# Attention of a fused two-layer kernel: row scores ahead of their head, one mask, another split of the subtractions, half projections

**Trace summary.** How to read it: one execution, slowest core, us unless ns; L and a number is a source line. 1 busy time by engine, 2 the same in 40 slices (tenths; PEclk the granted TensorE clock), 3 DMA queues, 4 the chain that set the end, 5 groups by cost and what they waited for, 6 DMA issues and landing times.

```text
span 2243.0 us, 27366 instructions
## 1 busy us (share of the span) xinstructions
PE 1808.7 (81%) x8596; PEld 1379.2 (61%) x8596; DVE 1533.7 (68%) x2838; ACT 996.5 (44%) x2113; POOL 1057.9 (47%) x1699
## 2 busy tenths in 40 slices
PE   6868788888866888878876878888887687978897
PEld 4657565566755666656665765665576475656666
DVE  4597866665668867666458886666555887766745
ACT  1303365565322345656331336556722043665643
POOL 0151366675133147667315127677722413766741
PEclk9989899999988889999988889999998898999999
DMA  5400433331410134332150043343141005333304
GB/s 223 178 1 1 113 102 97 90 88 33 169 49 1 49 98 108 91 95 67 30 202 1 1 113 90 78 109 89 35 174 54 1 1 146 90 95 81 85 25 188
DMA packets 92203, 187.26 MB, mean 83 GB/s; under 512 B 29119, under 2 KB 44287, under 8 KB 88326
## 3 DMA queue, kind: packets, MB, share of 16 engines
q1 hardware_dynamic: 84742, 171.66, 26.3%
q10 hardware_dynamic: 7296, 13.63, 2.1%
HBM read 129.39 MB, written 45.89 MB: 78 GB/s over the span
## 4 chain that ended last, share of the span: by engine, by line
PE 39%; DVE 16%; POOL 13%; DMA 10%; issue 8%; ACT 6%; DVEq 5%; SPq 1%; POOLq 1%; ACTq 0%
PE ps L367 7%; POOL plo L1316 6%; PE ps L663 5%; PE ps L490 5%; DMA q<-nmr 4%; PE ps L373 3%; DVE ps L1049 3%; DMA q_scratch<-hrow 3%; ACT phi L785 3%; PE ps L704 3%; PE ps L528 3%; PE ps L510 3%; PE ps L529 3%; PE ps L531 3%; POOL pT L1307 2%
## 5 line engine op out<-in xcount | busy, mean ns | idle before, releaser
L1049 DVE CUSTOM_DVE_ANT_0 ps<-ps,mrow 128x128 f32<-128x128 f32 (+7 forms) x512 | 384.0, 772 | 161.0 <-PE ps L490 160.7
L784 ACT ACTIVATE pT<-ps 128x512 f32<-128x512 f32 (+3 forms) x512 | 257.6, 503 | 286.8 <-POOL plo L1316 146.4
L785 ACT ACTIVATE phi<-ps 128x512 fp32r<-128x512 f32 (+3 forms) x768 | 377.6, 492 | 0.0
L1305 POOL TENSOR_SCALAR_AFFINE_SELECT phi<-phi 128x128 fp32r<-128x128 f32 x512 | 174.3, 340 | 404.9 <-ACT phi L785 400.5
L490 PE MATMUL ps<-khl,qhh 128*128 128x512 f32 (+3 forms) x768 | 241.5, 388 | 130.0 <-ACT phi L785 100.8
L510 PE MATMUL ps<-qhh,khl 128*128 128x512 f32 (+3 forms) x768 | 280.4, 365 | 50.6 <-DMA q<-nmr 37.7
L1316 POOL TENSOR_TENSOR plo<-pT,phi 128x512 fp32r<-128x512 f32 (+2 forms) x256 | 272.5, 1075 | 16.0
L511 PE MATMUL ps<-q,k 65*128 65x512 f32 (+3 forms) x768 | 272.1, 354 | 0.0
L528 PE MATMUL ps<-phi,vhi 128*65 128x512 f32 (+3 forms) x768 | 267.7, 349 | 2.0 <-POOL pT L1307 1.8
L531 PE MATMUL ps<-plo,vhi 128*65 128x512 f32 (+3 forms) x768 | 265.4, 346 | 4.2 <-POOL plo L1316 3.0
L529 PE MATMUL ps<-phi,vlo 128*65 128x512 f32 (+3 forms) x768 | 263.9, 344 | 0.0
(11 more groups left out here) (177 smaller groups left out, 3520.6 us busy)
## 6 DMA issues: line engine op xcount, KB each, us to landing
qhh<-q_scratch SPq DMA_DIRECT2D x112, 256.0 KB, 5.1
q_scratch<-hrow SPq DMA_DIRECT2D x24, 1024.0 KB, 5.5
mix<-inverse_scratch SPq DMA_DIRECT2D x64, 256.0 KB, 3.5
q<-q_scratch SPq DMA_DIRECT2D x56, 256.0 KB, 4.4
sgn<-sgn_scratch SPq DMA_DIRECT2D x8, 1024.0 KB, 13.6
Kf<-kf_scratch SPq DMA_DIRECT2D x4, 2048.0 KB, 17.3
khl<-k_scratch SPq DMA_DIRECT2D x24, 256.0 KB, 5.9
in_w<-in_w_scratch SPq DMA_DIRECT2D x4, 1536.0 KB, 10.8
```

The source lines that it names most:

```text
L784: A(full(n)[:, 0:hi - lo], ps[:, b, 0:hi - lo], ACT.Exp, scale=SCALE)
L785: A(phi[:, n % PRING, 0:hi - lo], ps[:, b, 0:hi - lo], ACT.Exp, scale=SCALE)\
L1049: V.tensor_tensor_reduce(out=v, in0=v, in1=mrow[:, L - n:L], scale=1.0, scalar=-3e38, op0=ALU.add, op1=ALU.max, accum_out=mx[:, u % 2, i:i ...
```

**Timings so far.**

| what | value |
|---|---|
| median of 3 runs | 2247.14 us (2245.51 to 2247.23) |
| the profiled execution | 2244.85 us, span 2243.0 us |
| TensorE matmul busy | 1808.7 us (81%) |
| VectorE busy | 1533.7 us (68%) |
| GpSimd busy | 1057.9 us (47%) |
| ScalarE busy | 996.5 us (44%) |

**Task.**

```python
q = (h @ Wq).reshape(b, s, 16, 64).transpose(0, 2, 1, 3)   # 16 heads, s = 1024
k = (h @ Wk)...                                            # 4 key/value heads
v = (h @ Wv)...
q, k = _apply_rope(q, cos, sin), _apply_rope(k, cos, sin)
scores = jnp.einsum('bkgqd,bkpd->bkgqp', qg, k) * scale
scores = jnp.where(causal, scores, -1e30)
probs = jax.nn.softmax(scores, axis=-1)
out = jnp.einsum('bkgqp,bkpd->bkgqd', probs, v)
return out @ Wo
```

**Modification.** The row scores 0 to 3 of a head are made two heads ahead, in blocks 8 to 11, and 4 to 7 one head ahead, in blocks 0 to 3; the maxima are negated at block 4 and turned at block 6. phi and plo become one tensor, psplit, so that one select masks both parts, after the subtraction instead of before it. The subtractions of blocks 4 to 9 are VectorE's, the others GpSimd's. Of the projections, one half (512 columns of queries for four heads) is made in each of the heads 0, 3, 4, 7 and 8, with one more ahead of head 0, and its store stands in that head.

```diff
--- before.py
+++ after.py
@@ -41,16 +41,32 @@
 SCALE = HD ** -0.5
 MASKED = -1e30
 QRING = 3
-GROUP_AT = {0: 1, GQ: 2, 2 * GQ: 3}
 PRING = 5
 FRING = 3
 BLOCKS = tuple((0, j) for j in range(4)) + tuple((1, j) for j in range(8))
 NBLK = len(BLOCKS)
 LAG = 4
-ROWS_AT = {0: (0, 1), 1: (2,), 2: (3,), 3: (4,), 4: (5,), 5: (6,), 6: (7,)}
-TURN_AT = 8
-POOL_LOW = BLOCKS[:6]
-DVE_LOW = BLOCKS[6:]
+AHEAD = 4
+TURN_AT = 6
+DVE_LOW = BLOCKS[4:10]
+POOL_LOW = tuple(b for b in BLOCKS if b not in DVE_LOW)
+PROJECT_AT = {(0, 4): 5, (3, 4): 6, (4, 4): 7, (7, 4): 8, (8, 4): 9}
+HIGH_AT = {(0, 7): 4, (1, 5): 5, (3, 9): 6, (4, 9): 7, (7, 9): 8, (8, 9): 9}
+LOW_AT = {(0, 10): 4, (1, 8): 5, (3, 11): 6, (4, 11): 7, (7, 11): 8, (8, 11): 9}
+STORE_IN = {0: 4, 1: 5, 3: 6, 4: 7, 7: 8, 8: 9}
+
+
+def rows_at(u, n):
+
+    if u == 0 and n < 4:
+        rows = [(1, 2 * n), (1, 2 * n + 1)]
+    elif n < 4:
+        rows = [(u + 1, AHEAD + n)]
+    else:
+        rows = [(u + 2, n - 8)] if n >= 8 else []
+    return [(w, i) for w, i in rows if w < HEADS]
+
+
 
 EXPERTS, TOPK = 8, 2
 
@@ -189,8 +205,7 @@
                 k2 = sb("k2", [HD + 1, 2, L], F32R, a3)
                 vhi = sb("vhi", [P, KV, NT, HD + 1], F32R, a3)
                 vlo = sb("vlo", [P, KV, NT, HD + 1], F32R, a3)
-                phi = sb("phi", [P, PRING, HALF], F32R, a3)
-                plo = sb("plo", [P, PRING, HALF], F32R, a3)
+                psplit = sb("psplit", [P, PRING, 2, HALF], F32R, a3)
                 pT = sb("pT", [P, FRING - 1, HALF], F32, a3)
                 mx = sb("mx", [P, 2, NT], F32, a3)
                 nm = sb("nm", [P, 2, NT], F32, a3)
@@ -220,7 +235,7 @@
         def split_of(k):
 
             if k < 2:
-                return (plo if k else phi)[:, 0:4, :].rearrange("p (a e) n -> p a e n", a=2)
+                return psplit[:, 2 * k:2 * k + 2, :, :]
             elif k != 3:
                 whole = hrow[:, :, :].rearrange("p t n -> p (t n)").rearrange("p (x n) -> p x n", x=4)
             else:
@@ -519,15 +534,17 @@
                     bk.take(pe, ("pv", u, c), until=(s["o_done"], NHALF * u + c + 1), at=c, counted=False)
                     if u == c == 0:
                         pe.wait_ge(s["v_done"], NT // 2)
-                if j * P >= c * HALF:
+                diagonal = j * P >= c * HALF
+                if diagonal:
                     pe.wait_ge(s["masked_done"], NT * u + j + 1)
                 else:
                     pe.wait_ge(s["exp_done"], n + 1)
                 o = ps[0:HD + 1, c, lo - c * HALF:HALF]
-                high, low = phi[:, n % PRING, 0:hi - lo], plo[:, n % PRING, 0:hi - lo]
+                high, low = psplit[:, n % PRING, 0, 0:hi - lo], psplit[:, n % PRING, 1, 0:hi - lo]
                 mm(o, vhi[:, g, j, :], high, start=j == 0, stop=False)
                 mm(o, vlo[:, g, j, :], high, start=False, stop=False)
-                pe.wait_ge(*low_made(n))
+                if not diagonal:
+                    pe.wait_ge(*low_made(n))
                 mm(o, vhi[:, g, j, :], low, start=False, stop=j == 4 * c + 3).then_inc(s["pv_done"], 1)
 
             def gated_rows(dt):
@@ -638,21 +655,18 @@
                     score_rows(0, i)
                 project_values(1)
                 turn_maxima(0)
-                for k in (4, 5):
-                    project(k, QCOL + GQ * HD)
+                project(4, QCOL + GQ * HD)
                 bk.low = 2
                 for u in range(HEADS):
                     for n, (c, j) in enumerate(BLOCKS):
                         score_cols(u, c, j)
-                        if u and n == 4 and u in GROUP_AT:
-                            g = GROUP_AT[u]
-                            project(2 * g + 2, QCOL + g * GQ * HD)
-                            project(2 * g + 3, QCOL + g * GQ * HD)
-                        if u + 1 < HEADS:
-                            for i in ROWS_AT.get(n, ()):
-                                score_rows(u + 1, i)
-                            if n == TURN_AT:
-                                turn_maxima(u + 1)
+                        if (u, n) in PROJECT_AT:
+                            k = PROJECT_AT[u, n]
+                            project(k, QCOL + (k // 2 - 1) * GQ * HD)
+                        for w, i in rows_at(u, n):
+                            score_rows(w, i)
+                        if n == TURN_AT and u + 1 < HEADS:
+                            turn_maxima(u + 1)
                         if NBLK * u + n >= LAG:
                             values(u if n >= LAG else u - 1, *BLOCKS[n - LAG])
                 for n in range(NBLK - LAG, NBLK):
@@ -782,7 +796,7 @@
                 if n >= FRING:
                     act.wait_ge(*low_made(n - FRING))
                 A(full(n)[:, 0:hi - lo], ps[:, b, 0:hi - lo], ACT.Exp, scale=SCALE)
-                A(phi[:, n % PRING, 0:hi - lo], ps[:, b, 0:hi - lo], ACT.Exp, scale=SCALE)\
+                A(psplit[:, n % PRING, 0, 0:hi - lo], ps[:, b, 0:hi - lo], ACT.Exp, scale=SCALE)\
                     .then_inc(s["exp_done"], 1)
 
             def summed(u, c):
@@ -864,14 +878,12 @@
                         exps(u, c, j)
                         if n == LAG and u:
                             summed(u - 1, 1)
-                        if n == 5 and u in GROUP_AT:
-                            high(2 * GROUP_AT[u] + 2)
+                        if n == TURN_AT and u + 1 < HEADS:
+                            turn_maxima(u + 1)
                         if n == 8:
                             summed(u, 0)
-                        if n == TURN_AT + 1 and u + 1 < HEADS:
-                            turn_maxima(u + 1)
-                    if u in GROUP_AT:
-                        high(2 * GROUP_AT[u] + 3)
+                        if (u, n) in HIGH_AT:
+                            high(HIGH_AT[u, n])
                 summed(HEADS - 1, 1)
                 for h in range(NHALF):
                     normed(LN_MOE, h, modb[:, 1, 2:4])
@@ -1064,12 +1076,9 @@
                                     ALU.subtract).then_inc(s["v_done"], 1)
 
             def score_low(u, c, j):
-                if j * P >= c * HALF:
-                    dve.wait_ge(s["masked_done"], NT * u + j + 1)
-                else:
-                    dve.wait_ge(s["exp_done"], NBLK * u + 4 * c + j + 1)
+                dve.wait_ge(s["exp_done"], NBLK * u + 4 * c + j + 1)
                 n, m = NBLK * u + 4 * c + j, HALF - max(0, j * P - c * HALF)
-                V.tensor_tensor(plo[:, n % PRING, 0:m], full(n)[:, 0:m], phi[:, n % PRING, 0:m].bitcast(F32), ALU.subtract)\
+                V.tensor_tensor(psplit[:, n % PRING, 1, 0:m], full(n)[:, 0:m], psplit[:, n % PRING, 0, 0:m].bitcast(F32), ALU.subtract)\
                     .then_inc(s["low_dve"], 1)
 
             def invert(u):
@@ -1192,31 +1201,24 @@
                 negate(0)
                 value_low(1)
                 rotate(4)
-                rotate(5)
                 for u in range(HEADS):
-                    w = u + 1
-                    k = 2 * GROUP_AT[u] + 2 if u in GROUP_AT else None
                     for n, blk in enumerate(BLOCKS):
-                        if n == 4 and k and u:
-                            rotate(k)
-                            rotate(k + 1)
-                        if w < HEADS:
-                            for i in ROWS_AT.get(n, ()):
-                                row_maxima(w, i)
+                        for w, i in rows_at(u, n):
+                            row_maxima(w, i)
+                        if n == 4 and u + 1 < HEADS:
+                            if u >= 1:
+                                dve.wait_ge(s["nmr_done"], u)
+                            negate(u + 1)
+                        if (u, n) in PROJECT_AT:
+                            rotate(PROJECT_AT[u, n])
+                        if blk in DVE_LOW:
+                            score_low(u, *blk)
+                        if n == 5 and u >= 2:
+                            scale(u - 2)
                         if n == 9 and u:
                             invert(u - 1)
-                        if n == 6 and w < HEADS:
-                            if w >= 2:
-                                dve.wait_ge(s["nmr_done"], w - 1)
-                            negate(w)
-                        if n == 7 and k:
-                            low(k)
-                        if blk in DVE_LOW:
-                            score_low(u, *blk)
-                        if n == 2 and u >= 2:
-                            scale(u - 2)
-                    if k:
-                        low(k + 1)
+                        if (u, n) in LOW_AT:
+                            low(LOW_AT[u, n])
                 scale(HEADS - 2)
                 invert(HEADS - 1)
                 scale(HEADS - 1)
@@ -1299,21 +1301,16 @@
                 add_bias(h, n)
 
             def mask(u, c, j):
-                pool.wait_ge(s["exp_done"], NBLK * u + 4 * c + j + 1)
                 n = NBLK * u + 4 * c + j
```

(40 more changed lines are left out.)

**After the run.** New time over old: 0.9402, so faster.

| | before | after |
|---|---|---|
| median of the runs | 2246.32 us (4 runs) | 2112.91 us (4 runs, 2107.62 to 2113.36) |
| ratio to before | | 0.9402, 95% interval 0.9385 to 0.9418 |
| TensorE matmul busy | 1808.7 us (81%) | 1788.9 us (85%) |
| VectorE busy | 1533.7 us (68%) | 1568.6 us (74%) |
| ScalarE busy | 996.5 us (44%) | 987.8 us (47%) |

The account below looks back on a forecast made before the run. Attention's TensorE was taken as close to the bound but held within heads and at key-group changes. Head savings of 16 to 19 us plus 12 us made 30 us a batch, 120 us over four: 2127 us, range 2075 to 2185.

Parts of the forecast that it names:

- The sum of 30 us a batch row: Attention stage: the gain in the heads plus the gain at changes of key group; over four batches, 120 us.
- its first term: Attention heads: earlier exponentials and maxima save 1.0 to 1.2 us a head, 16 to 19 us a batch.
- its second: Changes of key group: spreading the projections by halves removes 12 us a batch from three stalls of 9 us.
- Step 1: Attention heads: ScalarE's exponential released earlier from GpSimd, maxima's DMA no longer holding the start; 1.0 to 1.2 us a head.
- Step 2: Changes of key group: half a projection per head spreads the work; of three 9 us stalls, 12 us a batch go.
- Step 3: Changes of key group: the store is still waited for in SyncE's queue ahead of the next query loads; no separate size.
- Step 4: Subtractions: two blocks leave GpSimd, 2.6 us a head; 640 columns net, 0.7 to 0.9 us, fit on VectorE.
- The other side: Row scores two heads ahead: six 10 us stalls, 30 us a batch more against 16 gained, 2303 us; slower: chance 0.05.

**Why the prediction's time held and which of its steps did not.**

The time was forecast at 2127 us, between 2075 and 2185; it is 2112.9 us. The sum of 30 us a batch row came close to the measured 33.4, but in part by luck: its first term was less than half of what was measured, its second went the other way, and the two errors nearly cancel.

**Main cause: three parts that work only together.** In the kernel before, a head with no projection near it took 15.9 us, set by a loop: the 1.8 us DMA of the row maxima, the head's first scores, their exponentials with GpSimd's masks and subtractions, the last row score, its maximum on VectorE, the negation, the turn on TensorE and the copy on ScalarE. Row scores begun two heads ahead and maxima negated at block 4 take that loop off the path: with this part put back as it was, plain heads took 15.6 to 16.7 us and the kernel 2211.7 us, 4.3% of the old time above 2112.9 us. But the part does not work alone: put by itself into the kernel before, it made it 1% slower (2269.3 us), though its plain heads fell to 14.4 us. The kernels that were timed, by which parts are new in them (masks and shares taken as one part; "shares" means that VectorE subtracts blocks 4 to 9), with two stretches of the third batch row's attention:

| new parts | median us | faster by | nine heads with two changes of key group, us | five plain heads, us |
|---|---|---|---|---|
| none | 2246.3 | | 168.3 | 80.3 |
| rows | 2269.3 | -1.0% | 180.3 | 74.2 |
| masks and shares | 2225.7 | 1.0% | 166.6 | 77.4 |
| rows, projections | 2208.1 | 1.75% | 167.6 | 71.8 |
| projections, masks and shares | 2211.7 | 1.7% | 168.8 | 79.1 |
| rows, masks and shares | 2201.0 | 1.9% | 172.4 | 68.8 |
| all | 2112.9 | 6.0% | 154.3 | 66.6 |

Whichever of the three comes last adds 4.1 to 4.3%, so none of them is shown to be worth more than another. They differ in where they act. In the plain heads the row part brings most (79.1 us without it against 66.6 with all), masks and shares less (71.8 us without them), and the projections least (68.8); with all three TensorE becomes the bound there, 13.23 us of work in a head of 13.23 us. In the nine heads around the changes any one part left out loses nearly the whole gain: 167.6 to 172.4 us, where the kernel before had 168.3 and the changed one 154.3.

**Step 1, 1.0 to 1.2 us a head from the released exponentials and the earlier maxima: right in kind, less than half in size, and the order of the two causes turned round.** A plain head lost about 2.5 us, from 15.9 to 13.2 or 13.6 us. The prediction named first the selects and subtraction of GpSimd that ScalarE waits for. With only the two selects put back ahead of the subtraction, plain heads took 14.1 us and the kernel 2148.0 us; with only the old shares, 14.4 us and 2168.1 us; with new masks and shares alone on the kernel before, the heads still took 15.7 us and the kernel 2225.7 us, 1% less, while with both old and rows and projections new they took 14.4 us. The maxima were named last, with their DMA. It was chiefly the place of the negation: with the maxima merely negated and turned two blocks later, heads took 15.0 us and the kernel 2191.8 us, and TensorE waited 5.8 us for the negation and 0.5 us for the DMA in 80 us.

**Step 2, stalls of 9 us at each of three changes of group, 12 us of the 27 to go: this step failed.** Measured against the plain heads of its own kernel, a change of group costs no less than it did: two heads of 21.8 and 22.2 us against 16.0 before make 11.9 us, and in the changed kernel four heads over the next change (17.7, 17.6, 16.4 and 15.8 us) stand 13.9 us over four of 13.4 us. Over all nine heads the excess went from 24 to about 33 us. Nor was all of it a stall: of the 11.9 us, 7.0 are TensorE's own work on the projection (35.2 us busy in the two heads, 28.2 in two plain ones). What the spreading does is to keep the stall from growing when the rows run ahead. With both halves put back into one head, the changed kernel took 2201.0 us, 22 us a batch row more: ScalarE waited 8.1 us for the first half's store before it could round the second into the same buffer, its exponentials waited behind, and the head took 22.9 us. The Trainium skill, page "PSUM — Partial Sum Buffer", section "Engine vs sequencer instructions", says that the queues of ScalarE, VectorE and GpSimd are strictly first in, first out; the trace agrees, in these 8.1 us no exponential is begun.

**Step 3, the store is still waited for ahead of the next query loads: right.** In the changed kernel SyncE issues the second half's store at 1431.96 us and the loads of qhh only at 1437.42 us, and TensorE waits for them with the row scores of two heads ahead (waits, 1429.5 to 1446 us: us in total, times, longest):

```profile
PE ps L505 <- DMA qhh<-q_scratch: 2.6, 1, 2.6
```

That head holds 12.82 us of TensorE work in 16.42 us.

**Step 4, VectorE can take the work, 0.7 to 0.9 us a head, and GpSimd gives up 2.6 us: right, with both sizes off.** In a plain head VectorE's busy time went from 11.2 us to 11.3 in one and 11.6 in the next, and GpSimd's from 11.5 to 8.1 us.

**The other side.** The prediction's way to a slower kernel, rows two heads ahead that wait for their queries behind the stores, is real. With the row part alone the kernel was 1% slower; the heads at a change of key group grew from 22.2 to 24.7 and from 15.9 to 18.4 us; in the first ScalarE waited 10.8 us for a store, 7.3 us before, and in the second a row score of two heads ahead stood still for 4.8 us while its queries were loaded. It takes both projections in one head and the old masks and shares to make the kernel slower than before: with masks and shares renewed the clustered form took 2201.0 us, and with the projections apart 2208.1 us. It was priced at 2303 us for six stalls; it took 2269.3 us.

What stays open: no run had the projections alone, or only one of masks and shares without both other parts. The run without the row part kept the scaling of the output at its new place, and both runs with new shares and old rows have two more subtractions on VectorE ahead of the last maximum, so the old loop was not measured there with nothing else changed. That a head cannot be shorter than the longest of its loops fits the plain heads (15.9 us before, 15.7 with masks and shares, 14.4 with rows and projections, 13.2 with all). For the heads at a change of group, which of the loops holds them when the row part or the masks and shares are the old ones was not traced, and is only argued.

**What to carry to other kernels.**

Find the loop that closes once per iteration, through the engines and the DMA, and time its period by one instruction that occurs once in it; here it was the row maxima, more than the masks and subtractions that shared its chain, though they filled over a quarter of it (1564.99 to 1569.47 us of the 15.9). When several loops have nearly the same period, judge a part by leaving it out of the full change as well as by adding it alone: here the row part was worth 4.3% the one way and minus 1% the other, and any two of three parts brought under 2% where all three brought 6%. Before work is moved an iteration ahead, see to it that its inputs are stored and loaded an iteration earlier too.

**What the runs showed of the hardware that was not expected.**

VectorE's scaling of the output (64x1024 with two inputs) takes 1.21 us in a plain head of the kernel after, and 2.20 us where GpSimd's rotation of a projection runs beside it. The rotation's two instructions take 1.67 us, beside VectorE's subtractions, and 1.73 us, partly beside the scaling, against a median of 1.29 us in the kernel before:

```profile
1404.50 1.67 POOL L1320 TENSOR_TENSOR oT<-oT 128x512 f32<-128x512 f32 x1 [2.36 <-DVE oT L1040]
...
1406.13 1.73 POOL L1321 TENSOR_TENSOR oT<-oT 128x512 f32<-128x512 f32 x1
...
1406.75 2.20 DVE L1092 TENSOR_TENSOR oT<-work,mix 64x1024 f32<-64x1024 f32 x1
```

The Trainium skill, page "GPSIMD Engine Reference", section "8. Key points", says that GpSimd shares its SBUF interfaces with VectorE, in contention with VectorE instructions of two SBUF inputs; the trace agrees, with 1.0 us on that instruction. It is so at each of the 64 scalings of the run: 16 lie beside a rotation for 1.1 to 1.2 us and take 2.20 to 2.31 us, those beside one of GpSimd's selects for 0.23 to 0.35 us take 1.31 to 1.42 us, and those with nothing of GpSimd's beside them 1.21 or 1.22 us. The scaling grows by nearly all of the time that the two share.

The granted clock fell where TensorE had idled: it was 0.72 over the head of 24.73 us in which it had 14.01 us of work, and 1.00 over the plain heads of 14.40 us of the same kernel. With the row scores as before, TensorE waited 1.7 us for the negated maxima, until 1537.21 us; the 512-column matmuls right behind it moved the chain by 0.23 and 0.24 us, those from 1538.93 us on by 0.43 us each, and those from 1542.19 us on by 0.23 us again. 0.43 us is the level of 1.2 GHz (the granted clock from 1541.06 to 1542.00 us is 0.50) and 0.23 us that of 2.4 GHz (chain of that kernel):

```profile
1541.06 0.43 PE ps L543
...
1543.80 0.23 PE ps L543
```

So such a stall costs more than its own length.
